# Full-array dummy matmuls between the attention matmuls of a transformer layer on eight cores

## The chip, the cores and the metric

The kernel runs on all 8 NeuronCores of one Trainium2 chip, one batch element per core, with no exchange between cores. The metric is the device time of the slowest core in microseconds (us). TensorE's clock is granted by a throttle: 1.2 GHz (shown as 0.50) or 2.4 GHz (shown as 1.00), and values between where a limit of the die steps in.

## The reference, cut to what matters

Eight sequences of 2048 tokens with 1024 features. Everything below is done for each of them.

```
xn   = layernorm(x)
q, k = xn @ Wq.T, xn @ Wk.T          # 16 heads of 16 features
v    = xn @ Wv.T                     # 16 heads of 64 features
f(z) = [1, z / 2, (z outer z) / (sqrt(2) * 4)]    # second-order Taylor map of exp
A    = tril(f(q) @ f(k).T)           # per head, 2048 x 2048
y    = A @ v
y    = y * rsqrt(mean(y * y) + 1e-5) * g          # per head
attn = y @ Wo.T
h    = gelu(xn @ ternary(W1).T + b1)
ffn  = h @ ternary(W2).T + b2
out  = x + attn + ffn
```

The kernel uses f(q).f(k) = 1 + s/4 + s*s/32 with s = q.k. That is (s / sqrt(32) + 4 / sqrt(32))**2 + 0.5, with SC = 1 / sqrt(32) and BI = 4 / sqrt(32), so that one square per score and a running sum of v (for the 0.5) do it.

## The kernel before, in words

The program has one hand-written instruction stream per engine and semaphores between them. Nothing is scheduled by a tool: the order in each stream is the order in the code.

The stages, in order. (1) To about 200 us: layernorm on DVE and ACT, transposes by DMA, and sums of |W1| and |W2| on ACT from tiles that POOL's queue loads (`p1st`, L289 to L299). (2) To about 297 us: the projections q, k and v (L682 to L704), 48 groups of 8 matmuls with full 128x128 weights. (3) From 317 to 857 us: attention. (4) From 902 us: the output projection (L780 to L792), ternary weights and the first FFN product (L795 to L805), and the second (L812 to L828).

Attention (L730 to L758) goes over 8 pairs of heads, `p`. Within a pair it takes 16 steps, `m`. Step m does two things on TensorE:

- the scores of the 128 keys of block m against all later queries, for the even head and then the odd one. The weights are `kh_ext` with 16 rows and 128 columns, the moving side `qh_ext`, at most 512 columns at a time (`strip_chunks`: four chunks per head in steps 0 to 3, then three, two, and one in steps 12 to 15). They go to the four PSUM banks `psS` in turn, and each waits until the chunk four back has been squared (L749).
- the values of step m - 1 (`emit_av`, L707 to L723). The weights are a 128x64 slice of `v_tm`, the moving side the squared scores in `A_buf`. The even head adds to partitions 0 to 63 of `psY`, the odd head to 64 to 127.

The sum of a pair stands in `psY`, four banks of 512 columns, one per 512 queries. Each bank is opened by a matmul with one row of zeros (L734) and closed by another (`close_b`, L726), bank b after the values of step 4b + 3. DVE then takes the bank to `y_pair` (L427).

ACT squares two of every three score chunks (L636). DVE takes the third with a scaling and a product (L453 and L457), and multiplies the diagonal block by a triangular mask (L468). At the start of pair p both engines also have the normalization of earlier pairs in their streams (`rms_vec`, L403 and L406, which waits for the transposed y of pair p - 1 from DMA; `rms_vec2`, `rms_sca`, `rms_sca2`), ahead of the squares of pair p.

POOL's stream after the 32 loads of `p1st` waits for the last transposed y (`sYTT`, L300) and then loads `wo_bf` and the FFN's weights. `u_sb` (176 to 184 KB of each partition) is used by the layernorm alone.

Of the kernel before, what the change touches and what calls it, by code (L numbers as in the profile page):

```python
# [9 lines left out]
BF16 = mybir.dt.bfloat16  # L10
# [9 lines left out]
NT = 16  # L20
# [7 lines left out]
def strip_chunks(m):  # L28
    t0 = 128 * m
    first_end = 512 * (m // 4) + 512  # L30
    out = [(t0, first_end - t0)]
    b = first_end
    while b < T:
        out.append((b, 512))
        b += 512
    return out


def build_program():
# [18 lines left out]
    def at(name, shape, dt, off_kb):  # L58
        return nc.alloc_sbuf_tensor_at(name, shape, dt,
                                       offset=SBUF_BASE + int(off_kb * KB))  # L60
# [19 lines left out]
    v_tm = at("v_tm", [128, NT, D], BF16, 128)  # L80
# [8 lines left out]
    kT = at("kT", [128, 2, T], BF16, 168)  # L89
    x_re = at("x_re", [128, 2, D], F32, 168)  # L90
    u_sb = at("u_sb", [128, 2, D], F32, 176)
    A_buf = at("A_buf", [128, 4, T], BF16, 112)
    ones_scan = at("ones_scan", [128, T], BF16, 184)
    y_pair = at("y_pair", [128, T], BF16, 184)
# [29 lines left out]
    psY = nc.alloc_psum_tensor("psY", [128, T], F32)  # L124
# [3 lines left out]
    def S(name):  # L128
        return ctx.enter_context(nc.semaphore(name))
# [16 lines left out]
    sXN = S("sXN"); dXNT = DS("dXNT")  # L146
    sPQ = S("sPQ"); sPE = S("sPE"); dVT = DS("dVT"); sCUM = S("sCUM")
    sEXT = S("sEXT"); sSC = S("sSC"); sPOLY = S("sPOLY"); sPOLYV = S("sPOLYV"); sDM = S("sDM")
    sAV = S("sAV"); sYB = S("sYB"); sYE = S("sYE"); sYT = S("sYT")
    dP1L = DS("dP1L"); sP1R = S("sP1R"); sTHR = S("sTHR")  # L150
    sRMa = S("sRMa"); sRMb = S("sRMb"); sRMc = S("sRMc"); sRMcS = S("sRMcS")
    sLNr = S("sLNr"); sLNrc = S("sLNrc"); sRMr = S("sRMr")
    sFV = S("sFV")
# [124 lines left out]
    def gp_stream(e):  # L278
        e.dma_start(out=wq_bf[:], in_=wqT_d.rearrange("(c p) f -> p c f", p=128)
                    ).then_inc(sW, 16)  # L280
        e.dma_start(out=wk_bf[:], in_=wkT_d.rearrange("(c p) f -> p c f", p=128)
                    ).then_inc(sW, 16)
        e.iota(u_sb[:, 0, 0:128], [[1, 128]], base=0, channel_multiplier=-1,
               allow_small_or_imprecise_dtypes=True).then_inc(sG0, 1)
        e.dma_start(out=wv_bf[:], in_=wvT_d.rearrange("(c p) f -> p c f", p=128)
                    ).then_inc(sWv, 16)
        w1v = w1T_d.rearrange("(c p) f -> p c f", p=128)
        w2v = w2T_d.rearrange("(c p) f -> p c f", p=128)
        for i in range(32):  # L289
            if i >= 2:  # L290
                e.wait_ge(sP1R, i - 1)
            if i < 16:
                src = w1v[:, i // 2, (i % 2) * T:(i % 2 + 1) * T]
            else:
                src = w2v[:, 2 * (i - 16):2 * (i - 16) + 2, :]
            dst = p1st[:, i % 2, :]
            if i >= 16:
                dst = dst.rearrange("p (a b) -> p a b", a=2, b=1024)
            dP1L.inc(e.dma_start(out=dst, in_=src), i)  # L299
        e.wait_ge(sYTT, 16 * KD)  # L300
        e.dma_start(out=wo_bf[:], in_=woT_d.rearrange("(c p) f -> p c f", p=128)
                    ).then_inc(sWOG, 16)
        e.dma_start(out=b2_bf[:], in_=b2_d).then_inc(sWOG, 16)
        e.wait_ge(sYE, 32)
        for u in range(16):
            c, hf = u // 2, u % 2
            if u >= 2:
                e.wait_ge(sW1T, u - 1)
            dW1L.inc(e.dma_start(out=wst[:, u % 2, :],
                                 in_=w1T_d[c * 128:(c + 1) * 128,  # L310
                                           hf * T:(hf + 1) * T]), u)
        e.wait_ge(sW1T, 16)
        for j in range(32):
            if j >= 2:
                e.wait_ge(sW2T, j - 1)
            dW2L.inc(e.dma_start(out=wst[:, j % 2, 0:D],
                                 in_=w2T_d[j * 128:(j + 1) * 128, :]), j)
            e.wait_ge(sW2T, j + 1)
            dW2S.inc(e.dma_start(out=w2t_scr[j], in_=w2tb[:, j % 2, :]), j)
        dOUT1.wait_all(e, NT)  # L320
        for t in (0, 1):
            dXRE.inc(e.dma_start(out=x_re[:, t, :],
                                 in_=x_d[t * 128:(t + 1) * 128, :]), t)
        for ts in range(NT):
            if ts + 2 < NT:
                tt = ts + 2
                e.wait_ge(sO2E, 2 * (tt - 1))
                dXRE.inc(e.dma_start(out=x_re[:, tt % 2, :],
                                     in_=x_d[tt * 128:(tt + 1) * 128, :]), tt)
            e.wait_ge(sO2E, 2 * (ts + 1))  # L330
            dOUT2.inc(e.dma_start(out=out_d[ts * 128:(ts + 1) * 128, :],
                                  in_=out_sb[:, ts % 2, :],
                                  accum_op=ALU.add), ts)
        dOUT1.wait_all(e, NT)
        dOUT2.wait_all(e, NT)
# [344 lines left out]
    def ten_stream(e):  # L680
        e.wait_ge(sW, 32)
        for i, (kind, a, b) in enumerate(proj):  # L682
# [9 lines left out]
            for c in range(KD):  # L692
# [6 lines left out]
                else:  # L699
# [3 lines left out]
                              stop=(c == KD - 1))  # L703
            mm.then_inc(sPQ, 1)  # L704
        e.wait_ge(sPE, 48)
        e.wait_ge(sCUM, 8)
        def emit_av(e, p, m):  # L707
            chs = strip_chunks(m)
            for hi, h in ((0, 2 * p), (1, 2 * p + 1)):
                gs = strip_of[(p, m, hi)]  # L710
                for ci, (t0, w) in enumerate(chs):
                    idx = poly_idx[(p, m, hi, ci)]
                    if ci == 0:
                        e.wait_ge(sDM, dm_of[(p, m, hi)] + 1)
                    elif owner[idx] == "S":
                        e.wait_ge(sPOLY, cntS[idx])
                    else:
                        e.wait_ge(sPOLYV, cntV[idx])
                    e.matmul(psY[64 * hi:64 * hi + 64, t0:t0 + w],  # L719
                             v_tm[:, m, h * E:(h + 1) * E],  # L720
                             A_buf[:, gs % 4, t0:t0 + w],
                             start=False, stop=False)
                e.sem_inc(sAV, 1)  # L723

        def close_b(e, p, b):
            e.matmul(psY[:, 512 * b:512 * (b + 1)], zrow_bf[:],  # L726
                     vTc[0:1, 0, 0:4, :], start=False,
                     stop=True).then_inc(sYB, 1)

        for p in range(8):  # L730
            for b in range(4):
                if p > 0:
                    e.wait_ge(sYE, 4 * (p - 1) + b + 1)
                e.matmul(psY[:, 512 * b:512 * (b + 1)], zrow_bf[:],  # L734
                         vTc[0:1, 0, 0:4, :], start=True, stop=False)
            for m in range(NT):
                chs = strip_chunks(m)
                for hi, h in ((0, 2 * p), (1, 2 * p + 1)):
                    if m == 0 and hi == 0:
                        e.wait_ge(sEXT, 64 * (p + 1))  # L740
                    for ci, (t0, w) in enumerate(chs):
                        idx = poly_idx[(p, m, hi, ci)]
                        if idx >= 4:
                            oidx = idx - 4
                            if owner[oidx] == "S":
                                e.wait_ge(sPOLY, cntS[oidx])
                            else:
                                e.wait_ge(sPOLYV, cntV[oidx])
                        e.matmul(psS[idx % 4][:, 0:w],  # L749
                                 kh_ext[:, hi, m * 128:(m + 1) * 128],  # L750
                                 qh_ext[:, hi, t0:t0 + w],
                                 start=True, stop=True).then_inc(sSC, 1)
                if m > 0:
                    emit_av(e, p, m - 1)
                    if (m - 1) % 4 == 3:
                        close_b(e, p, (m - 1) // 4)
            emit_av(e, p, NT - 1)
            close_b(e, p, 3)  # L758
# [5 lines left out]
                 stop=True).then_inc(sTHR, 1)  # L764
# [5 lines left out]
                 stop=True).then_inc(sTHR, 1)  # L770
# [9 lines left out]
        for t in range(NT):  # L780
            for dh in range(2):
# [4 lines left out]
                for c in range(KD):  # L786
                    e.matmul(ps, yT[:, c, t * 128:(t + 1) * 128],  # L787
                             wo_bf[:, c, dh * 512:(dh + 1) * 512],
                             start=(c == 0), stop=False)
                e.matmul(ps, ones1_bf[:],  # L790
                         b2_bf[0:1, dh * 512:(dh + 1) * 512],
                         start=False, stop=True).then_inc(sWO, 1)  # L792
        e.wait_ge(sW1T, 16)
        dXNT.wait_all(e, NT)
        for i in range(128):  # L795
# [4 lines left out]
            for c in range(KD):  # L800
# [3 lines left out]
                              start=(c == 0), stop=(c == KD - 1))  # L804
# [7 lines left out]
        for ts in range(NT):  # L812
            k = ts // 2
            e.wait_ge(dHGR.s[k % 2], 64 * (k // 2 + 1))
            for dh in range(2):
# [4 lines left out]
                for j in range(32):  # L820
                    if ts == 0 and dh == 0:
# [5 lines left out]
                                  start=(j == 0), stop=(j == 31))  # L827
                mm.then_inc(sO2, 1)  # L828

    with ctx:  # L830
        with nc.Block() as block:
            block.sync(sync_stream)
            block.tensor(ten_stream)
            block.vector(vec_stream)
            block.scalar(sca_stream)
            block.gpsimd(gp_stream)
# [29 lines left out]
```

## Time and profile before

| | us |
|---|---|
| median of 3 runs | 1590.81 (1587.48 to 1596.53) |
| the profiled execution | 1592.02 |
| its span on the slowest core (7) | 1590.5 |
| spans of the eight cores | 1570.9 to 1590.5 |
| busy on core 7: TensorE matmuls | 1067.5 |
| DVE | 567.8 |
| ACT | 533.0 |
| POOL | 92.9 |
| attention, first score matmul to last value matmul | 316.6 to 856.3 |

A matmul's busy time runs from its start to its modelled end and holds the drain of the array; matmuls overlap, so the time from one start to the next is shorter than the mean duration. The share of busy time is over stages with different limits, so each stage is read by itself. The columns x3, x8 count instructions that the view has merged; the idle time in brackets is that of the engine just before the row, with what ended it.

### The profile page before, as it was taken

The page shows a single profiled execution, that of the slowest core. Times are in us where ns is not written, and L with a number is a line of the kernel's source. Part 1 is how long each engine was busy: PE and PEld are TensorE (multiplying, and loading weights), DVE is VectorE, ACT ScalarE, POOL GpSimd, SP SyncE. Part 2 cuts the span into 40 slices and gives each one's busy share as a digit, 9 for nine tenths or more (in the row PEclk, how much of TensorE's full clock was granted, in tenths as well). Part 3 has the DMA queues.
Part 4 walks back from the last instruction along what each step waited for, and adds up shares of the span by engine and source line. Part 5 has one row for each costly group of instructions (what it writes and reads, how often), then busy time and mean ns, then how long its engine had stood idle before and what let it go on. Part 6 is the DMA issues. An engine that isn't in the chain of part 4 may idle for free.

```text
span 1590.5 us, 15881 instructions; the slowest of 8 cores (1570.9 to 1590.5 us)
## 1 busy us (share of the span) xinstructions
PE 1067.5 (67%) x4072; PEld 394.0 (25%) x4072; DVE 567.8 (36%) x1295; ACT 533.0 (34%) x886; POOL 92.9 (6%) x154
## 2 busy tenths in 40 slices
PE   0000199577969769696875394498889802999996
PEld 0000034222212112121221131243333301444442
DVE  1222102765555555565466343522222200101010
ACT  1554432154646556565655121133333300000000
POOL 1111100000000000000000000011111100011110
PEclk9999988655555555555555597799999955999998
DMA  9887911401010020101102784454455465465562
GB/s 185 257 267 250 255 27 35 79 1 21 1 21 10 12 34 1 34 1 34 30 5 40 183 280 178 152 167 150 160 162 163 156 169 145 106 176 142 138 157 49
DMA packets 154324, 176.17 MB, mean 111 GB/s; under 512 B 73856, under 2 KB 125056, under 8 KB 150144
## 3 DMA queue, kind: packets, MB, share of 16 engines
q0 software_dynamic: 24928, 97.53, 22.1%
q1 hardware_dynamic: 129312, 77.63, 18.9%
q8 instruction: 39, 0.64, 0.2%
q14 instruction: 45, 0.37, 0.1%
HBM read 119.56 MB, written 41.94 MB: 102 GB/s over the span
## 4 chain that ended last, share of the span: by engine, by line
PE 42%; DMA 33%; DVE 12%; issue 7%; SPq 2%; POOL 1%; ACT 1%; DVEq 0%; POOLq 0%; ACTq 0%
PE psS L749 13%; DMA wst<-w2T 10%; PE psY L719 9%; PE psS L823 7%; PE psS L702 6%; DMA p1st<-w1T 5%; DMA hg_ts<-hg_scr 4%; DMA xnT<-xn_tm 3%; DMA w_sb<-w2t_scr 3%; PE psY L823 3%; DMA y_tm<-y_pair 2%; PE psS L787 2%; DVE pv L453 2%; PE psY L787 2%; DVE jw2a L548 2%
## 5 line engine op out<-in xcount | busy, mean ns | idle before, releaser
L636 ACT ACTIVATE A_buf<-psS,consts 128x512 bf16<-128x512 f32 (+3 forms) x427 | 282.1, 712 | 254.6 <-PE psS L749 244.4
L749 PE MATMUL psS<-qh_ext,kh_ext 16*128 16x512 bf16 (+3 forms) x640 | 268.8, 552 | 114.1 <-DVE A_buf L457 87.5
L801 PE MATMUL psS<-xnT,w_sb 128*128 128x512 bf16 x1024 | 228.4, 381 | 70.3 <-DVE w_sb L512 39.1
L453 DVE TENSOR_SCALAR pv<-psS 128x512 bf16<-128x512 f32 (+3 forms) x213 | 129.6, 609 | 116.4 <-PE psS L749 109.8
L823 PE MATMUL psS<-w_sb,hg_ts 128*128 128x512 bf16 x512 | 116.2, 389 | 75.9 <-DMA hg_ts<-hg_scr 73.9
L719 PE MATMUL psY<-A_buf,v_tm 128*64 128x512 bf16 (+3 forms) x640 | 158.0, 565 | 6.5 <-DVE A_buf L468 5.7
L702 PE MATMUL psS<-xnT,wq_bf 128*128 128x512 bf16 x64 | 21.6, 511 | 195.7 <-DMA xnT<-xn_tm 195.7
L801 PEld LDWEIGHTS psS<-xnT,w_sb 128*128 128x128 bf16 x1024 | 98.1, 98 | 200.4 <-issue 89.7
L749 PEld LDWEIGHTS psS<-qh_ext,kh_ext 16*128 16x128 bf16 x640 | 66.5, 116 | 317.3 <-issue 313.5
L669 ACT ACTIVATE hgst<-psS,consts 128x512 bf16<-128x512 f32 x128 | 85.3, 686 | 174.4 <-DMA hg_scr<-hgst 108.2
L823 PE MATMUL psY<-w_sb,hg_ts 128*128 128x512 bf16 x512 | 111.8, 379 | 0.0
L576 ACT ACTIVATE ajunk<-p1st 128x2048 bf16<-128x2048 f32 x32 | 61.1, 1910 | 101.4 <-DMA p1st<-w1T 55.0
L548 DVE TENSOR_SCALAR jw2a<-wst,consts 128x1024 bf16<-128x1024 f32 x32 | 24.1, 753 | 195.7 <-DMA wst<-w2T 195.7
L457 DVE TENSOR_TENSOR A_buf<-pv 128x512 bf16<-128x512 bf16 (+3 forms) x213 | 82.0, 385 | 22.5 <-DVE pv L453 0.5
L823 PEld LDWEIGHTS psS<-w_sb,hg_ts 128*128 128x128 bf16 x512 | 50.7, 100 | 141.4 <-issue 85.5
L393 DVE TENSOR_TENSOR_SCAN vTc<-vTc,ones_scan 128x128 bf16<-128x128 bf16 x128 | 47.8, 451 | 85.9 <-DMA vTc<-v_tm 85.9
L719 PEld LDWEIGHTS psY<-A_buf,v_tm 128*64 128x64 bf16 x640 | 56.0, 146 | 88.6 <-issue 81.9
L538 DVE TENSOR_TENSOR out_sb<-psS,x_re 128x512 f32<-128x512 f32 x16 | 11.1, 692 | 175.5 <-PE psS L823 175.5
L702 PE MATMUL psS<-wv_bf,xnT 128*128 128x512 bf16 x256 | 66.2, 431 | 0.0
L823 PEld LDWEIGHTS psY<-w_sb,hg_ts 128*128 128x128 bf16 x512 | 50.1, 98 | 60.4
L702 PEld LDWEIGHTS psS<-xnT,wq_bf 128*128 128x128 bf16 x64 | 7.5, 122 | 209.3 <-issue 206.2
L468 DVE TENSOR_TENSOR A_buf<-A_buf,tril_bf 128x128 bf16<-128x128 bf16 x256 | 48.4, 220 | 9.1 <-ACT A_buf L636 7.0
(93 smaller groups left out, 645.1 us busy)
## 6 DMA issues: line engine op xcount, KB each, us to landing
p1st<-w1T POOLq DMA_DIRECT2D x16, 1024.0 KB, 7.4
p1st<-w2T POOLq DMA_DIRECT2D x16, 1024.0 KB, 7.9
wst<-w1T POOLq DMA_DIRECT2D x16, 1024.0 KB, 8.2
wst<-w2T POOLq DMA_DIRECT2D x32, 512.0 KB, 4.8
hg_scr<-hgst SPq DMA_DIRECT2D x128, 128.0 KB, 2.6
hg_ts<-hg_scr SPq DMA_DIRECT2D x32, 512.0 KB, 8.2
x_roll<-x SPq DMA_DIRECT2D x16, 512.0 KB, 7.9
out<-out_sb SPq DMA_DIRECT2D x16, 512.0 KB, 4.1
```

Source lines behind the costliest of these rows:

```text
L453: pub(e.tensor_scalar(pv[:, slot, 0:w], psS[idx % 4][:, 0:w], SC, BI, ALU.mult, ALU.add))
L457: e.tensor_tensor(A_buf[:, gs % 4, t0:t0 + w], pv[:, slot, 0:w], pv[:, slot, 0:w], ALU.mult).then_inc(sPOLYV, 1)
L548: pub(e.tensor_single_scalar(jw2a[:, j % 2, :], src, cc(C_T2), ALU.is_gt))
L576: e.activation(ajunk[:], p1st[:, i % 2, :], AF.Abs, accum_out=cc(col)).then_inc(sP1R, 1)
L636: e.activation(A_buf[:, gs % 4, t0:t0 + w], psS[idx % 4][:, 0:w], AF.Square, bias=cc(C_CBI), scale=cc(C_CSC)).then_inc(sPOLY, 1)
L669: e.activation(hgst[:, i % 2, :], ps[:], AF.Gelu, bias=consts[:, C_B1 + j:C_B1 + j + 1]).then_inc(sHGs, 1)
L702: mm = e.matmul(ps[:], lhsT, rhs, start=(c == 0), stop=(c == KD - 1))
L719: e.matmul(psY[64 * hi:64 * hi + 64, t0:t0 + w], v_tm[:, m, h * E:(h + 1) * E], A_buf[:, gs % 4, t0:t0 + w], start=False, stop=False)
L749: e.matmul(psS[idx % 4][:, 0:w], kh_ext[:, hi, m * 128:(m + 1) * 128], qh_ext[:, hi, t0:t0 + w], start=True, stop=True).then_inc(sSC, 1)
L787: e.matmul(ps, yT[:, c, t * 128:(t + 1) * 128], wo_bf[:, c, dh * 512:(dh + 1) * 512], start=(c == 0), stop=False)
L801: mm = e.matmul(ps[:], w12_sb[:, c * FF + j * 128:c * FF + j * 128 + 128], xnT[:, 4 * tb:4 * tb + 4, c, :], start=(c == 0), stop=(c == KD ...
L823: mm = e.matmul(ps, hg_ts[:, k % 2, j, (ts % 2) * 128:(ts % 2) * 128 + 128], w12_sb[:, j * D + dh * 512:j * D + (dh + 1) * 512], start=(j ...
```

## The change

512 more matmuls are put into the attention stage, with weights `zlhs` of 128x128 zeros and 512 columns of `v_tm` as the moving side. They add zero to the last bank of `psY`, which is open through the whole pair. One stands behind each head's scores in a step, and one behind each head's values. POOL fills `zlhs` once, in the place of `u_sb`, after the layernorm; TensorE waits for it once ahead of the first pair.

```diff
+    zlhs = at("zlhs", [128, 128], BF16, 176)
...
-    dP1L = DS("dP1L"); sP1R = S("sP1R"); sTHR = S("sTHR")
+    dP1L = DS("dP1L"); sP1R = S("sP1R"); sTHR = S("sTHR"); sZL = S("sZL")
...
             dP1L.inc(e.dma_start(out=dst, in_=src), i)
+        e.wait_ge(sXN, NT)
+        e.memset(zlhs[:], 0.0).then_inc(sZL, 1)
         e.wait_ge(sYTT, 16 * KD)
...
+        def dummy_mm(e):
+            e.matmul(psY[:, 1536:2048], zlhs[:], v_tm[:, 0, 0:512],
+                     start=False, stop=False)
+
         def emit_av(e, p, m):
...
                 e.sem_inc(sAV, 1)
+                dummy_mm(e)
...
+        e.wait_ge(sZL, 1)
         for p in range(8):
...
                                  start=True, stop=True).then_inc(sSC, 1)
+                    dummy_mm(e)
                 if m > 0:
                     emit_av(e, p, m - 1)
```

TensorE, step 1 of the first pair, before. L749 are scores, L719 values.

```order
L749 MATMUL psS<-qh_ext,kh_ext 128x384
L749 MATMUL psS<-qh_ext,kh_ext 128x512 x3
L749 MATMUL psS<-qh_ext,kh_ext 128x384
L749 MATMUL psS<-qh_ext,kh_ext 128x512 x3
L719 MATMUL psY<-A_buf,v_tm 64x512 x8
```

The same step after the change. L711 is the dummy; the scores are now L758 and the values L726.

```order
L758 MATMUL psS<-qh_ext,kh_ext 128x384
L758 MATMUL psS<-qh_ext,kh_ext 128x512 x3
L711 MATMUL psY<-v_tm,zlhs 128x512
L758 MATMUL psS<-qh_ext,kh_ext 128x384
L758 MATMUL psS<-qh_ext,kh_ext 128x512 x3
L711 MATMUL psY<-v_tm,zlhs 128x512
L726 MATMUL psY<-A_buf,v_tm 64x512 x4
L711 MATMUL psY<-v_tm,zlhs 128x512
L726 MATMUL psY<-A_buf,v_tm 64x512 x4
L711 MATMUL psY<-v_tm,zlhs 128x512
```

Nothing has changed places; what ran as three blocks is now cut into eight pieces, and the values of the two heads (eight in a row before) stand apart.

TensorE, the end of the first pair before: step 15 (two scores of 128 columns), its values, and the closing of the last bank.

```order
L749 MATMUL psS<-qh_ext,kh_ext 128x128 x2
L719 MATMUL psY<-A_buf,v_tm 64x256 x2
L719 MATMUL psY<-A_buf,v_tm 64x128 x2
L726 MATMUL psY<-vTc,zrow_bf 128x512
```

After the change, from the first score of step 15 on:

```order
L758 MATMUL psS<-qh_ext,kh_ext 128x128
L711 MATMUL psY<-v_tm,zlhs 128x512
L758 MATMUL psS<-qh_ext,kh_ext 128x128
L711 MATMUL psY<-v_tm,zlhs 128x512
L726 MATMUL psY<-A_buf,v_tm 64x256
L711 MATMUL psY<-v_tm,zlhs 128x512
L726 MATMUL psY<-A_buf,v_tm 64x256
```

The number of dummies per step is the same at every m, while scores and values get shorter, so here most columns are those of dummies.

## Rows read from the trace of the kernel before

**Rows 1.** The cores: span and mean granted clock.

```profile
core 7: 1590.5 us, clock 0.756
```

**Rows 2.** The page, part 2: granted clock in 40 slices of the span, in tenths.

```profile
PEclk9999988655555555555555597799999955999998
```

**Rows 3.** Windows: stretch, us, busy (count) by engine, granted clock, DMA share, GB/s.

```profile
583.40:654.40 71.00, 55.08 (x169) 16.11 (x169) 41.29 (x111) 39.27 (x72) 0.00 (x0) 0.50 0.12 19
...
sum 540.00, PE 436.78 PEld 126.58 DVE 319.30 ACT 303.29 POOL 0.00; mean PE 54.60 PEld 15.82 DVE 39.91 ACT 37.91 POOL 0.00
```

**Rows 4.** The same view of pair 4: step 0, step 1, steps 2 to 15.

```profile
583.40:598.24 14.84, 3.50 (x8) 0.99 (x9) 8.64 (x26) 2.73 (x6) 0.00 (x0) 0.50 0.45 72
598.24:604.40 6.16, 5.92 (x17) 1.75 (x16) 4.64 (x12) 4.58 (x7) 0.00 (x0) 0.50 0.00 0
604.40:650.60 46.20, 43.41 (x141) 12.89 (x141) 27.32 (x73) 28.96 (x48) 0.00 (x0) 0.50 0.01 2
```

**Rows 5.** Timeline of TensorE, 582 to 600: start, us, what, count, idle before.

```profile
583.43 1.86 PE L749 MATMUL psS<-qh_ext,kh_ext 16*128 16x512 bf16 x4 [0.81 <-DMA kh_ext<-kT]
596.61 3.92 PE L749 MATMUL psS<-qh_ext,kh_ext 16*128 16x512 bf16 x8 [11.32 <-DVE A_buf L457]
```

**Rows 6.** Waits in attention, 316 to 860: us in total, times, longest.

```profile
PE psS L749 <- DVE A_buf L457: 87.5, 36, 11.3
...
DVE ysq L403 <- DMA y_tm<-y_pair: 44.0, 7, 7.0
...
PE psY L719 <- DVE A_buf L468: 5.7, 13, 0.7
```

**Rows 7.** Timeline of TensorE, pair 4, steps 1 to 5.

```profile
602.30 2.19 PE L719 MATMUL psY<-A_buf,v_tm 128*64 128x512 bf16 x8
604.42 2.44 PE L749 MATMUL psS<-qh_ext,kh_ext 16*128 16x256 bf16 x6
607.14 1.01 PE L749 MATMUL psS<-qh_ext,kh_ext 16*128 16x512 bf16 x2 [0.27 <-DVE A_buf L457]
...
617.76 0.58 PE L749 MATMUL psS<-qh_ext,kh_ext 16*128 16x512 bf16 x1 [0.20 <-DVE A_buf L457]
618.27 1.87 PE L719 MATMUL psY<-A_buf,v_tm 128*64 128x128 bf16 x8
```

**Rows 8.** Groups by shape in attention: busy, mean ns, idle before.

```profile
L719 PE MATMUL psY<-A_buf,v_tm 128*64 128x512 bf16 x448 | 127.0, 632 | 0.0
...
L719 PE MATMUL psY<-A_buf,v_tm 128*64 128x384 bf16 x64 | 20.6, 515 | 2.3 <-DVE A_buf L468 2.3
...
L719 PE MATMUL psY<-A_buf,v_tm 128*64 128x128 bf16 x64 | 14.4, 303 | 3.5 <-DVE A_buf L468 2.9
```

**Rows 9.** Timeline of TensorE in the output projection: full tiles and bias rows.

```profile
908.54 0.38 PE L790 MATMUL psS<-b_bf,ones_bf 1*128 1x512 bf16 x1
908.86 1.90 PE L787 MATMUL psY<-wo_bf,yT 128*128 128x512 bf16 x8
910.69 0.38 PE L790 MATMUL psY<-b_bf,ones_bf 1*128 1x512 bf16 x1
```

**Rows 10.** Groups by shape of ACT and DVE in attention.

```profile
L636 ACT ACTIVATE A_buf<-psS,consts 128x512 bf16<-128x512 f32 x301 | 220.9, 776 | 185.4 <-PE psS L749 180.8 <-PEq L723 3.4
...
L453 DVE TENSOR_SCALAR pv<-psS 128x512 bf16<-128x512 f32 x147 | 101.4, 689 | 89.5 <-PE psS L749 83.3 <-PEq L723 4.8
L457 DVE TENSOR_TENSOR A_buf<-pv 128x512 bf16<-128x512 bf16 x147 | 62.5, 425 | 15.6 <-DVE pv L453 0.5
```

**Rows 11.** Windows of TensorE alone: stretch, us, busy (count), granted clock, DMA, GB/s.

```profile
205.00:210.00 5.00, 3.89 (x10) 0.50 0.08 15
210.00:215.00 5.00, 5.00 (x23) 0.91 0.00 0
290.00:300.00 10.00, 8.35 (x32) 0.80 0.09 18
300.00:310.00 10.00, 0.00 (x0) 0.50 0.84 162
```

## The prediction, made before the changed kernel had run

> **What bounds the kernel now.** I began with the cores and the row of granted clock. Core 7 is the slowest, and the others lie within 1.3% of it [rows 1]. The clock digits show 5 (of 10) in every slice from about 300 to 890 us [rows 2]: the whole attention stage runs TensorE at 1.2 GHz. Next I cut the attention stage by head pair. The eight pairs take 540.0 us, 67.5 each; TensorE is busy 436.8 us of it, DVE 319.3 and ACT 303.3, and DMA does next to nothing [rows 3]. Then I cut one pair into its steps m (one step is the score matmuls of 128 keys for two heads, and the value matmuls of the step before). Step 0 lasts 14.8 us and TensorE works 3.5 of them; step 1 has it busy 5.92 of 6.16 us, and the rest of the pair 43.4 of 46.2 [rows 4]. The reason for step 0 is a wait of 11.3 us, on DVE's square of a score chunk [rows 5], because DVE sits behind the normalization of the pair before, which waits up to 7.0 us for a transposing DMA [rows 6]. So each pair is one fixed wait of some 11 us, which TensorE's speed does not touch, and 15 steps in which TensorE, at 1.2 GHz, is the bound. In those steps a wait for DVE is 0.2 to 0.3 us now and then [rows 7].
>
> Two more things must be read from the timeline before the change can be priced. First, four 512-column score matmuls take 1.86 us with 0.58 for the last alone [rows 5], so one follows the next by (1.86 - 0.58) / 3 = 0.427 us, which is 512 columns at 1.2 GHz. Second, eight value matmuls of 512 columns take 2.19 us [rows 7]. One after the other they would take 7 x 0.427 + 0.63 = 3.62. They use 64 columns of the array each, the even head the left half and the odd head the right, and the two halves run side by side: 4 x 0.427 + 0.28 + some drain. The other section in these rows, with 1664 columns per head, takes 1.87 and would take 2.97 in series: 1.10 saved, and 1664 / 1.2 - 0.28 us gives 1.11. So a section with n columns per head saves n / 1.2 GHz - 0.28 us.
>
> The Trainium skill (TensorE: Matmul & The Clock Gate, the part "What overlaps and what doesn't") says that matmuls start and end strictly in program order, and only weight loads overlap. By that rule the odd head's four could not begin beside the even head's, and the loss of pairing priced below (80 us) would be nothing: 1876 instead of 1956. The 2.19 us of the row is not to be had in that order, so here the measurement decides.
>
> **The change part by part.** It adds 512 dummy matmuls (8 pairs x 16 steps x 4): 128x128 zero weights, 512 columns, added onto bank 3 of psY. They stand after each head's scores and after each head's values.
>
> (a) Their own time. At 1.2 GHz 512 x 0.427 = 218.6 us. One per pair, behind the first head's scores of step 0, lies in the 11 us wait: 8 x 0.43 = 3.4 off. That leaves 215. None of the others is covered, since in steps 1 to 15 TensorE is the bound.
>
> (b) Lost pairing. The dummy between the even and the odd head's values fills all columns of the array and stands in order between them, so the odd head can't start until it is through. The value matmuls have 448 x 512 + 64 x (384 + 256 + 128) = 278,528 columns [rows 8] (the 256-column group counts 64 like its two neighbours), of which half is per head: 139,264 / 1.2 = 116.1 us, less 128 sections x 0.28 = 35.8. That costs 80 us. The bound below is 0, if the halves somehow still overlap; above it is 116.
>
> (c) Changes of tile shape. After a full-tile matmul, one of a single row starts 908.86 - 908.54 = 0.32 us from the next full one, where 512 columns take 0.217 at full clock ((1.90 - 0.38) / 7); so a change costs 0.10 us, and as much on the way in: 910.69 - 908.86 = 1.83 for eight, where 8 x 0.217 is 1.73 [rows 9]. From values to scores it is 604.42 - (602.30 + 0.28 + 4 x 0.427) = 0.13 us [rows 7]. The kernel before changes shape twice a step, the new one eight times: scores, dummy, scores, dummy, values, dummy, values, dummy. Over 128 steps that is 768 more, at 0.11: 84 us. The change between the dummy's tile and the 128x64 one is not in this trace; if it is free, only two more per step cost, 28 us. If each costs 0.15 it is 115. I take 84, since every change of shape that the rows show costs 0.10 to 0.13.
>
> (d) Waits that the dummies fill. TensorE waits 87.5 us in 36 waits for DVE's squares [rows 6]. Eight of them are the long ones at the pairs' starts; the other 28 lie in steps 1 to 15 and are some 0.3 us each [rows 7], 9 us. Another 5.7 us go to the masked diagonal block [rows 6]. About 15 us are swallowed. Bounds 0 and 15.
>
> (e) The weights' memset on POOL and the wait for the last normalized tile. Both lie at about 200 us, after the weight-sum loads were issued and long before the first score matmul at 316 us. Behind it in POOL's queue stands only the load of wo, which waits for the last transposed y near 883 us. If that cover were gone, the price would be one memset, under 1 us. TensorE's one added wait is for the same memset: nothing.
>
> (f) Outside attention nothing moves. ACT and DVE get more time per step than they need: a step of eight 512-column chunks is 5.3 ACT squares of 0.776 = 4.1 us, or 2.7 DVE pairs of 0.689 + 0.425 = 3.0 us [rows 10], against 9 us of TensorE.
>
> Sum at 1.2 GHz: 215 + 80 + 84 - 15 = +364 us, on the profiled execution's 1592.0 (its span 1590.5; the median of the runs is 1590.8, 0.1% lower): **1956 us**. Cross-check on one step: step 1 has 3840 score, 4096 value and 2048 dummy columns, 9984 / 1.2 = 8.3 us, and eight changes, 0.9: 9.2 us against 6.16 [rows 4]. Ends: low 28 for (c), and the full 15: 308, so about 1900; high 115 for (c) and nothing for (d), 410: 2002.
>
> **Whether the clock rises decides the rest.** What the trace shows: 43.4 of 46.2 us busy with scores on 16 rows and values on 64 columns, and a granted clock of 0.50 throughout [rows 4]. When 128x128 matmuls come in a dense row the clock goes to 1.00 soon after (3.89 of 5 us busy at 0.50, then 0.91 in the next 5 us); it is 0.50 in the first stretch without any matmul [rows 11]. So dense full tiles bring it up and the thin tiles of attention don't. The new stream is a mix: in step 1, 2048 of 9984 columns are full tiles, in the middle of a pair a third, with the other matmuls as thin as before, and the pair still begins with 11 us of wait, which would drop the clock again. Nothing in the rows has the clock come up in such a mix, and I forecast that it stays at 0.50, except perhaps for a few us at a pair's end, where the dummies are most of the columns.
>
> The Trainium skill (same page, "Why this matters for your kernels") asks only that TensorE be kept busy without long gaps for the full clock. By it attention would be at full clock already, after step 0; the trace has 0.50 in 46 us that are 94% busy, so it does not hold for such tiles. What it would mean for the dummies is the second rival.
>
> **Rivals.**
> 1. The clock comes up in step 1 or 2 and stays to the pair's end (11%). 99,328 columns per pair in steps 1 to 15 are 194 x 512, at 0.217: 42.1 us. 125 changes at 0.10: 12.5. Step 0 with its last dummy 15.2, the pair's edge 3.3: 73.1 us per pair against 67.5, +45 us in all, and step 1 still at 1.2 GHz, +4.2 x 8 = 34: about 1671. For it: 128x128 tiles now stand at every half step. Against: rows 4 and 11 as above. If it were cut to 0.81, as the cores' limit did to the projections (0.80 in the 10 us to 300 us [rows 11]), some 80 us more.
> 2. The clock goes up and down within each pair (13%): half way, (1956 + 1671) / 2 = 1813.
> 3. Faster (3%). The full clock holds from step 0 and a change of shape beside a full tile hides: 42.1 + 15 + 3.3 = 60.4 us per pair against 67.5, 8 x 7.1 = 57 less: 1535. The point where it turns is (67.5 - 60.4) / 125 = 0.057 us per change at full clock; the rows have 0.10 at that clock, which is what speaks against it. The chance that all this lands within 0.5% (8 us) of before, about the least that can be told from no change here, is 2%.
>
> That the change does not do what it says, raise the clock, is the forecast itself (71%). It reads: all cost, no gain, since even at full clock the dummies and the lost pairing eat what the clock gives.
>
> **How the numbers follow.** The time is that of the forecast, 1956; its own range is 1900 to 2002. With the middle case a part of the swing must be in: 1800 to 2002 leaves out the full-clock cases (14%, with half of the swing some 20%). Slower by over 0.5%: 71 + 13 + 11 = 95%; within 0.5%: 2%; faster: 3%.
>
> **What would show it.** Step by step in the new profile: granted clock 0.50 in every stretch of attention; a pair at some 113 us instead of 67.5; eight value matmuls as two sections of four, 1.7 us each with a dummy between them and no overlap; 0.10 to 0.14 us between a dummy and its neighbours; the wait in step 0 still about 11 us; everything after attention the same length, about 365 us later. It is wrong if the clock row shows 9 in those slices, or if the two heads' values still overlap.

## The result, and the profile after

| | before | after |
|---|---|---|
| median of 10 runs, us | 1592.7 | 1799.3 |
| ratio, 95% interval | | 1.126 (1.121 to 1.131) |
| profiled execution, span of its slowest core | 1590.5 | 1774.9 (core 4) |
| attention, first score to last value | 540.0 | 717.4 |

The change costs 207 us by the medians, 13%. The ratio leaves out executions in a slower state of the chip, in which the cores of one die show a lower clock, and by it the cost is 200 us. The forecast was 1956 us, and the measured time lies just below the low end of its range (1800). The second rival, a clock that goes up and down, had 1813 us and 13% of the chance. The profiled execution of after is the fastest of its ten (1776.8 us), so the traces differ by 184 us and the medians by 207.

Of the 184 us between the traces, 177 are in attention; the stage begins 5 us later, and what follows it is 2 us longer (735.9 us from the last value on, 733.9 before). The windows view gives the whole stage and everything from the output projection on (columns: stretch, us, busy and count of PE, PEld, DVE, ACT, POOL, granted clock, DMA share, GB/s); after:

```profile
321.60:1039.00 717.40, 607.97 (x1815) 170.70 (x1851) 320.33 (x866) 303.17 (x514) 0.00 (x0) 0.73 0.06 11
1091.00:1774.90 683.90, 518.39 (x2292) 222.52 (x2318) 142.01 (x171) 104.10 (x160) 65.31 (x109) 0.91 0.54 157
```

Attention grew from 540.0 [rows 3] to 717.4 us, with the busy time of DVE and ACT unchanged (319 and 303 us before). The second row, the rest of the kernel, takes 684 us against 688.5 before. The clock is the news: 0.73 on average in attention, where it was 0.50. With two levels that means 0.46 of the stage, some 330 us, at 2.4 GHz. The page's row of the clock, where before had 5 in every slice of attention [rows 2]:

```profile
PEclk9999999596656677876687877959999995699998
```

The same view by pair shows that the swing is not even (pairs 1, 4 and 6; before, 67.5 us each [rows 3]):

```profile
403.70:506.00 102.30, 90.13 (x228) 23.07 (x233) 38.98 (x94) 35.03 (x54) 0.00 (x0) 0.60 0.04 8
...
690.20:774.40 84.20, 68.02 (x229) 20.54 (x233) 41.54 (x111) 38.52 (x71) 0.00 (x0) 0.82 0.11 16
...
870.10:953.40 83.30, 69.78 (x229) 20.53 (x233) 38.48 (x109) 40.16 (x71) 0.00 (x0) 0.79 0.09 17
```

The eight pairs run the same instructions and take 82 to 102 us. What differs is the clock. In steps 3 to 7 of pair 1 it turns over within each step. Stretches of 2 us show it (PE, clock, DMA share, GB/s); by the timeline, the first and the fourth are scores and their dummies for the most part, the second, third and last values and theirs:

```profile
439.00:441.00 2.00, 1.70 (x6) 0.94 0.00 0
441.00:443.00 2.00, 2.00 (x6) 0.50 0.00 0
443.00:445.00 2.00, 2.00 (x7) 0.71 0.00 0
445.00:447.00 2.00, 1.68 (x7) 1.00 0.00 0
447.00:449.00 2.00, 1.63 (x4) 0.65 0.00 0
449.00:451.00 2.00, 2.00 (x5) 0.50 0.00 0
```

From step 8 on it settled at one level to the pair's end: at 0.50 in pair 1, at 1.00 in pair 6. Those two are not the only courses. In pair 5 the clock lies at 0.50 in the second half too, and comes up near the end:

```profile
820.00:850.00 30.00, 29.53 (x67) 0.50 0.00 1
852.00:866.00 14.00, 13.53 (x50) 0.94 0.01 1
```

The eight cores have 64 pairs. In 45 the clock is at 1.00 for the last 20 us or more, in 12 it comes up as in pair 5, in 7 it stays at 0.50 to the end as in pair 1.

So the same step can be read at both levels. Step 8 (and the closing of bank 1) and the steps 9 to 15, first in pair 1, then in pair 6:

```profile
463.20:469.90 6.70, 6.70 (x17) 1.39 (x17) 1.48 (x4) 2.22 (x3) 0.00 (x0) 0.50 0.01 2
469.90:499.00 29.10, 28.63 (x63) 5.81 (x62) 9.36 (x26) 7.70 (x12) 0.00 (x0) 0.50 0.00 1
927.10:930.90 3.80, 3.55 (x15) 1.09 (x16) 2.51 (x6) 1.45 (x2) 0.00 (x0) 1.00 0.01 2
930.90:948.00 17.10, 16.84 (x64) 5.03 (x63) 8.59 (x26) 7.62 (x12) 0.00 (x0) 1.00 0.00 1
```

The timeline of TensorE in step 8 of pair 1 (start, us, line, what, count), to set beside [rows 7]:

```profile
463.17 1.03 PE L758 MATMUL psS<-qh_ext,kh_ext 16*128 16x512 bf16 x2
464.13 0.61 PE L711 MATMUL psY<-v_tm,zlhs 128*128 128x512 bf16 x1
464.67 1.03 PE L758 MATMUL psS<-qh_ext,kh_ext 16*128 16x512 bf16 x2
465.63 0.61 PE L711 MATMUL psY<-v_tm,zlhs 128*128 128x512 bf16 x1
466.17 1.17 PE L726 MATMUL psY<-A_buf,v_tm 128*64 128x128 bf16 x3
467.27 0.61 PE L711 MATMUL psY<-v_tm,zlhs 128*128 128x512 bf16 x1
467.81 1.17 PE L726 MATMUL psY<-A_buf,v_tm 128*64 128x128 bf16 x3
468.91 0.61 PE L711 MATMUL psY<-v_tm,zlhs 128*128 128x512 bf16 x1
```

The two heads' values (1152 columns each) begin 467.81 - 466.17 = 1.64 us apart, with the dummy between them: no overlap is left. Two scores take 2 x 0.427 = 0.854, and the dummy starts 0.96 after the first of them, so the change of shape costs 0.11; from values to dummy it is 1.10 - 0.96 = 0.14.

### The profile page after: what moved, and what is told of

Read it like the earlier page. It is cut to its first block, busy times and chain, and to the rows that moved or that the text cites. A ratio compares the mean times of both kernels' runs of the same rounds, so it can differ in the third digit from the quotient of the medians.

```text
span 1774.9 us, 16839 instructions; the slowest of 8 cores (1736.5 to 1774.9 us)
## 1 busy us (share of the span) xinstructions
PE 1225.5 (69%) x4515; PEld 435.4 (25%) x4584; DVE 569.4 (32%) x1295; ACT 532.8 (30%) x886; POOL 93.8 (5%) x155
## 4 chain that ended last, share of the span: by engine, by line
PE 48%; DMA 30%; DVE 10%; issue 7%; ACT 2%; SPq 1%; POOL 1%; DVEq 0%; POOLq 0%; ACTq 0%
PE psY L726 11%; DMA wst<-w2T 9%; PE psY L711 9%; PE psS L758 8%; PE psS L833 6%; DMA p1st<-w1T 5%; PE psS L705 4%; DMA xnT<-xn_tm 4%; PE psY L833 4%; DMA w_sb<-w2t_scr 3%; DMA hg_ts<-hg_scr 2%; DMA y_tm<-y_pair 2%; PE psS L797 2%; PE psY L797 2%; DVE pv L456 1%
## 5 line engine op out<-in xcount | busy, mean ns | idle before, releaser
L758 PE MATMUL psS<-qh_ext,kh_ext 16*128 16x512 bf16 (+3 forms) x640 | 210.7, 416 | 116.0 <-DVE A_buf L460 85.9
L726 PE MATMUL psY<-A_buf,v_tm 128*64 128x512 bf16 (+3 forms) x640 | 225.1, 464 | 8.7 <-issue 4.8
L711 PE MATMUL psY<-v_tm,zlhs 128*128 128x512 bf16 x476 | 219.8, 462 | 0.0
L758 PEld LDWEIGHTS psS<-qh_ext,kh_ext 16*128 16x128 bf16 x640 | 52.8, 98 | 224.1 <-issue 215.1
L711 PEld LDWEIGHTS psY<-v_tm,zlhs 128*128 128x128 bf16 x512 | 50.5, 99 | 223.1 <-issue 217.4
L726 PEld LDWEIGHTS psY<-A_buf,v_tm 128*64 128x64 bf16 x640 | 64.3, 130 | 101.7 <-issue 95.3
```

What stands on the lines that cost most here:

```text
L711: e.matmul(psY[:, 1536:2048], zlhs[:], v_tm[:, 0, 0:512], start=False, stop=False)
L726: e.matmul(psY[64 * hi:64 * hi + 64, t0:t0 + w], v_tm[:, m, h * E:(h + 1) * E], A_buf[:, gs % 4, t0:t0 + w], start=False, stop=False)
L758: e.matmul(psS[idx % 4][:, 0:w], kh_ext[:, hi, m * 128:(m + 1) * 128], qh_ext[:, hi, t0:t0 + w], start=True, stop=True).then_inc(sSC, 1)
```

## The experiments

Each was timed beside the kernel before on the same chip. The medians of before were 1604.6 us beside the pairing kept, the one-column, the thin and the padded run, and 1598.8 beside the other four; so kernels are compared by their ratios to before. The windows of attention below are of the slowest core and begin 2 to 4 us after its first score. Theory A: the dummies' own full tiles bring the clock up. Theory B: it is the two heads' values, which run one after the other now.

**Pairing kept.** Both value dummies behind the odd head.

```diff
             for hi, h in ((0, 2 * p), (1, 2 * p + 1)):
                 ...
                 e.sem_inc(sAV, 1)
-                dummy_mm(e)
+            dummy_mm(e)
+            dummy_mm(e)
```

> The kernel after, but both value dummies of a step stand behind the odd head's values (even values, odd values, dummy, dummy), so that the two heads' values can run side by side again. Still 512 dummies. Theory A, the dummies' own full tiles bring the clock up: the granted clock swings as in the kernel after (mean 0.82 to 0.85 over the span), and the time falls by the pairing (80 us at 1.2 GHz, 36 at 2.4, say 55) and by 256 changes of tile shape at 0.11 (28): about 1715 us. Theory B, the clock came up because the values of the two heads, now one after the other, keep all 128 rows of the array at work for longer: with the pairing back the clock is mostly at 0.50 in attention, and the time is 1592 + 215 + 56 - 15 = about 1850 us.

Measured 1806.1 us, ratio 1.127 (1.117 to 1.136): no faster than the kernel after. The pairing is back (eight values in 1.93 us, then two dummies), and most of the clock is gone. Timeline of TensorE, then attention in the windows view:

```profile
705.31 1.93 PE L726 MATMUL psY<-A_buf,v_tm 128*64 128x512 bf16 x8
707.17 1.03 PE L711 MATMUL psY<-v_tm,zlhs 128*128 128x512 bf16 x2
708.14 1.67 PE L759 MATMUL psS<-qh_ext,kh_ext 16*128 16x256 bf16 x4
```

```profile
334.00:1061.00 727.00, 652.51 (x1842) 142.02 (x1842) 320.10 (x857) 308.48 (x510) 0.00 (x0) 0.53 0.06 11
```

0.53 on average, against 0.73, with the same 512 dummies. So the dummies alone, theory A, don't explain the clock of the kernel after. The time lies between the two forecasts and nearer to B's 1850. Over the whole span the eight cores have 0.73 to 0.78, where the kernel after has 0.82 to 0.85 and before 0.74 to 0.77.

The full clock is not out of reach here, though. It came up in the second half of 8 of the 64 pairs and held to their end; the others end at 0.50. Pair 2 of the same core, and the same part of pair 3:

```profile
565.00:589.00 24.00, 23.74 (x114) 1.00 0.01 3
655.00:680.00 25.00, 25.00 (x66) 0.50 0.00 0
```

One thing more was changed by this edit: the two value dummies now stand back to back, where the kernel after spreads them. No run moves the dummies and leaves the values as they are, so how much of the difference is the values' and how much the spacing's is not shown.

**Dummies of one column.**

```diff
-            e.matmul(psY[:, 1536:2048], zlhs[:], v_tm[:, 0, 0:512],
+            e.matmul(psY[:, 1536:1537], zlhs[:], v_tm[:, 0, 0:1],
```

> The kernel after with dummies of 1 column in place of 512: the same order, the same changes of tile shape and the same separation of the two heads' values, but no time of their own. If the clock stays at 0.50 (theory A, it needs the dummies' columns): 1592 + 80 (pairing) + 84 (changes of shape) - 10 = 1746 us. Theory B: the values one after the other bring the clock up in part of each pair: below 1720 us, with stretches at 1.00 in the first steps of a pair.

Measured 1760.9 us, ratio 1.096 (1.088 to 1.105). That is 156 us over before; terms (b) and (c) with 10 us of waits filled gave 154. Attention:

```profile
327.00:1022.00 695.00, 605.92 (x1845) 187.62 (x1845) 319.14 (x859) 302.43 (x511) 0.00 (x0) 0.52 0.07 12
```

With the values parted but almost nothing in the dummies the clock is at 0.52, so theory B alone fails too. The run also prices the parting and the changes of shape by themselves (nearly so, as the clock was a little above 0.50): 512 matmuls that compute one column each cost 10%.

**Thin dummies.** 16 rows in place of 128, 512 columns.

```diff
-            e.matmul(psY[:, 1536:2048], zlhs[:], v_tm[:, 0, 0:512],
+            e.matmul(psY[:, 1536:2048], zlhs[0:16, :], v_tm[0:16, 0, 0:512],
```

> The kernel after with dummies on 16 rows (16x128 weights, 512 columns), as thin as the scores. They cost the same time and part the values, but they change the tile shape only beside values (256 more changes, not 768). Theory A, full-tile dummies raise the clock: it stays at 0.50 and the time is 1592 + 215 + 80 + 31 - 15 = 1903 us. Theory B: part of each pair at the full clock, 1830 us or less.

Measured 1892.8 us, ratio 1.179 (1.170 to 1.188), 288 us over before where 311 was expected for a clock at 0.50.

```profile
330.00:1159.00 829.00, 753.50 (x1844) 208.39 (x1845) 319.80 (x857) 305.61 (x510) 0.00 (x0) 0.52 0.05 10
```

The same columns in the same places as the kernel after, and values parted as there, but thin tiles: 0.52. In this order of work it takes full tiles.

**Dummies behind the values only.** 256 of them; the ones behind the scores are gone.

```diff
                                  start=True, stop=True).then_inc(sSC, 1)
-                    dummy_mm(e)
```

> The kernel after without the dummies behind the scores: 256 dummies, only behind each head's values (values, dummy, values, dummy). If the clock stayed at 0.50: 1592 + 109 (dummies) + 80 (pairing) + 42 (three more changes of shape per step) - 15 = 1808 us. If the part that brings the clock up is the drawn-out value section with its dummies, the clock swings as in the kernel after, and with half the dummies the time is well below it: about 1700 us. At the full clock from step 1 on it would be 1592 - 8 x 5 = 1550 us.

Measured 1777.9 us, ratio 1.111 (1.108 to 1.114).

```profile
321.00:1040.00 719.00, 615.12 (x1589) 161.35 (x1589) 316.99 (x859) 298.21 (x511) 0.00 (x0) 0.59 0.07 11
```

Neither forecast met: 78 us over the one for a swinging clock, 30 under the cold one. The mean clock is 0.59. Half the dummies save their own time and give up more than half of the time at the full clock (0.18 of the stage is left, some 130 us against 330), so the total moves by 1% only. The dummies behind the scores have a part in the clock as well.

**Dummies in the wait only.** 32 full-tile dummies per pair behind the first four scores, nothing in the steps.

```diff
                 e.sem_inc(sAV, 1)
-                dummy_mm(e)
...
-                    dummy_mm(e)
+                    if m == 0 and hi == 0:
+                        for _ in range(32):
+                            dummy_mm(e)
```

> The kernel before with 32 full-tile dummies per pair, all behind the first four scores of step 0, where TensorE waits 10 to 11 us for DVE; nothing between scores and values later on. They should take 32 x 0.427 = 13.7 us at 1.2 GHz, or about 9 if the clock comes up on the way. If the clock, once up, holds over the thin tiles of the steps: attention at 1.00, a pair about 57 us, 1510 us in all. If it falls back as soon as the dummies end: 1592 plus 0 to 3 us per pair for what sticks out of the wait, 1592 to 1616 us.

Measured 1602.9 us, ratio 1.002 (0.999 to 1.005): no change that can be told. Timeline of TensorE at the start of pair 4 and, below it, the granted clock of the stretches:

```profile
584.70 1.86 PE L757 MATMUL psS<-qh_ext,kh_ext 16*128 16x512 bf16 x4 [1.46 <-DMA kh_ext<-kT]
586.50 9.16 PE L711 MATMUL psY<-v_tm,zlhs 128*128 128x512 bf16 x32
597.35 0.80 PE L757 MATMUL psS<-qh_ext,kh_ext 16*128 16x512 bf16 x3 [1.69 <-DVE A_buf L460]
```

```profile
586.50:597.35 10.85, 9.16 (x34) 0.80 0.44 82
597.35:602.60 5.25, 4.00 (x12) 0.85 0.00 0
602.60:610.00 7.40, 7.12 (x25) 0.50 0.00 0
610.00:650.00 40.00, 37.64 (x123) 0.50 0.01 1
```

The dummies fit into the wait of [rows 5] and bring the clock up for nothing. It lasts until about 602 us, still in step 1; then the scores and values of the kernel before let it drop and it stays at 0.50. Bringing the clock up is not enough here; the work itself has to keep it.

**Scores on 128 rows, no dummies.** The operands lie on 128 partitions, zero below row 16. The columns and their order are those of before.

```diff
-    kh_ext = at("kh_ext", [16, 2, T], BF16, 80)
+    kh_ext = at("kh_ext", [128, 2, T], BF16, 80)
-    qh_ext = at("qh_ext", [16, 2, T], BF16, 192)
+    qh_ext = at("qh_ext", [128, 2, T], BF16, 192)
...
+        e.memset(kh_ext[:], 0.0).then_inc(sPD, 1)
+        e.memset(qh_ext[:], 0.0).then_inc(sPD, 1)
...
+        e.wait_ge(sPD, 2)
...
-                e.dma_start(out=qh_ext[:, h % 2, :],
+                e.dma_start(out=qh_ext[0:16, h % 2, :],
```

> No dummies at all: the kernel before, with the scores' operands laid out on 128 partitions, rows 16 to 127 zero, so that every score matmul is a full 128x128 tile at the same number of columns; two memsets on POOL at about 200 us are added. If it is full tiles at work, zero or not, that bring the clock up: attention at 1.00 from step 1 or 2 of each pair; steps then bound by ACT (4.1 us where 8 chunks are squared) and not by TensorE, a pair about 57 us in place of 67.5, so 1592 - 84 = about 1510 us. If rows of zeros don't count for the clock: 0.50 throughout and 1593 us, no change.

Measured 1521.2 us, ratio 0.948 (0.942 to 0.955): 5% faster than before and, by the two ratios, 16% faster than the change under study.

```profile
327.00:784.00 457.00, 308.75 (x1313) 119.82 (x1335) 312.78 (x860) 296.36 (x512) 0.00 (x0) 0.84 0.10 18
```

In pair 2 the clock is 0.55 from 442 to 453 us, in the wait and the scores behind it, and 1.00 from 453 on, in the steps, and a pair takes 57 to 60 us. Steps are now held by the squares, as the timeline of pair 2 shows: waits for DVE and ACT in each step, where before they came now and then.

```profile
454.85 0.93 PE L752 MATMUL psS<-qh_ext,kh_ext 128*128 128x256 bf16 x4
456.21 0.54 PE L752 MATMUL psS<-qh_ext,kh_ext 128*128 128x256 bf16 x2 [0.43 <-DVE A_buf L460]
457.04 0.68 PE L752 MATMUL psS<-qh_ext,kh_ext 128*128 128x512 bf16 x2 [0.29 <-ACT A_buf L639]
457.65 1.48 PE L722 MATMUL psY<-A_buf,v_tm 128*64 128x384 bf16 x8
```

**Padded scores and the 512 dummies.** Both edits together.

> Both together: scores on 128 rows (zeros below row 16), and the 512 dummies of the kernel after. The clock should be at 1.00 from step 1 or 2 of each pair, so this shows what the dummies cost at the full clock. Per pair 99,328 columns at 0.217 per 512 = 42.1 us, 62 changes of tile shape (only beside values now) at 0.10 = 6.2, step 0 and edge 18.5, step 1 in part at 1.2 GHz 3: 70 us against 67.5 before, so 1592 + 20 = about 1610 us, some 90 us over the padded scores alone. If the step were bound by ACT and DVE there, it would stay near the padded kernel's time, 1521 to 1540.

Measured 1635.1 us, ratio 1.022 (1.019 to 1.026).

```profile
334.00:906.00 572.00, 461.98 (x1844) 158.07 (x1843) 316.35 (x859) 297.78 (x512) 0.00 (x0) 0.90 0.08 14
```

This is the change with the clock up (0.90, and 0.84 without the dummies), and with fewer changes of tile shape, since the scores now have the dummies' shape. Taken each against before on its own chip, the two runs are 36 us over and 83 under, so the dummies cost some 120 us (90 expected). Against before the whole is still slower. The claim that even the full clock would not pay for them is borne out, with the clock brought up by other means: the first rival had 79 us over before, less 63 changes of shape per pair at 0.10 (50 us) is 29, and the run has 36.

**Padded scores and the dummies in the wait.**

> Scores on 128 rows and the 32 dummies in the wait of step 0, no others: the clock should be up when step 1 begins. With the padded scores alone steps 1 and 2 of each pair lose 1 to 2 us to the slow clock: 8 to 16 us less than that kernel, 1505 to 1513 us. If step 1 is bound by ACT and DVE anyway, or the dummies stick out of the wait: no difference, 1521 us.

Measured 1519.6 us, ratio 0.951 (0.948 to 0.955): no difference from the padded scores alone (0.948). The mean clock of attention is 0.91 in place of 0.84, and the time does not move. In pair 2 the eleven scores from the end of the wait to the first values take 4.9 us without the dummies (448.50 to 453.36, at 0.50 for the most part, with one wait of 0.42) and 5.1 with them (447.70 to 452.77, with three waits of 0.25 to 0.32 for DVE and ACT): what the clock gives goes into waits for the squares. And it did not hold: from 453 to 455 us it was at 0.50. This was the second forecast, 1521.

## Why the prediction was wrong

The step that failed is "I forecast that it stays at 0.50". Attention ran 0.46 of its time at the full clock. The sum for 1.2 GHz alone puts attention at 540 + 364 = 904 us; it took 717 in the trace, so some 330 us at 2.4 GHz gave back about 187.

The forecast had one exception, "a few us at a pair's end, where the dummies are most of the columns". It was right in place and too small: in 57 of the 64 pairs the last 10 us are at 1.00, in 45 the last 20 us or more.

Why the step failed. I had priced the parting of the two heads' values as a loss of 80 us, and left the new stream otherwise "as thin as before" when I asked about the clock. But the change does two things at once: it puts in full tiles, and it draws the value matmuls out to nearly twice their length (eight in 2.19 us before, two sections of 1.6 to 1.9 us now). The runs show that the clock comes up with both and hardly with one: full dummies and paired values 0.53, parted values with one-column dummies 0.52, with thin ones 0.52, both together 0.73. That the drawn-out values, and not the spacing of the dummies, make the difference to the first of these is argued and not shown. The rows that I argued from [rows 4, 11] held neither state between thin and dense, so 71% for "stays at 0.50" was more than they could carry, and 13% for the swing was too little. The swing's 1813 us lies within 14 us of the result, but it was the midpoint of two other sums and no working of the swing, so that it came so near is luck.

The parts, by the prediction's own steps:

- (a) to (c), the cost at 1.2 GHz, came out as priced. Step 8 has 6912 columns: 5.76 us and eight changes at 0.11 make 6.64; it took 6.70 in pair 1. The one-column run gives (b) and (c) 156 us where 154 was forecast. The thin run, with fewer changes of shape, gives the three together 288 us where 311 was expected, with a few per cent of its time at the full clock. The change of shape between dummy and values, not in the trace of before, costs 0.14, so it is no cheaper than the others.
- At 2.4 GHz the same step is 6912 columns at 0.217 per 512, 2.93, and 8 x 0.10: 3.73. It took 3.80 in pair 6. The first rival's pair of 73 us plus 4 for a slow step 1 was not seen whole, since on this core the clock swung in the first half of every pair; the best were 82 to 84.
- (d) was put at 15 us of waits filled. TensorE's waits for the squares and the mask were 93.2 us before [rows 6]; they are 74.7 in the thin run and 84.2 in the one-column run, at a clock near 0.50, but 94.2 in the kernel after. At 1.2 GHz the term holds; with part of the stage at 2.4 GHz nothing of it is left.
- (e), (f) and the fixed wait of step 0 stood as forecast: the wait for DVE is still 11.2 us at its longest, the part after attention is within 2 us of before, and DVE and ACT wait for TensorE (rows below).
- The Trainium skill (TensorE: Matmul & The Clock Gate, "What overlaps and what doesn't") has matmuls start and end strictly in program order. The prediction took this to rule out all overlap of the two heads; that goes too far, since in that order the odd head's first could still run beside the even head's last. The same page of the Trainium skill ("Why this matters for your kernels") has small matmuls on different column groups run at the same time. The trace of before agrees with that and does not keep the order. The even head's four values stand ahead of the odd head's four, and they use the same columns, so in that order the second could not start less than 0.427 us after the first. Yet the second starts 0.30 us after the first (two narrow windows of the timeline, at 602.3 and at 603.0, each with the matmuls then at work):

```profile
602.30 0.63 PE L719 MATMUL psY<-A_buf,v_tm 128*64 128x512 bf16 x1
602.60 1.03 PE L719 MATMUL psY<-A_buf,v_tm 128*64 128x512 bf16 x3
```

The one-column run agrees that the overlap was real: it costs 156 us where the changes of shape alone would make 84 - 10 = 74, so the parting has 82, priced at 80.

The waits view of attention after, for (d) to (f):

```profile
ACT A_buf L639 <- PE psS L758: 431.1, 186, 20.1
DVE pv L456 <- PE psS L758: 235.1, 135, 5.0
...
PE psS L758 <- DVE A_buf L460: 85.9, 32, 11.2
```

The numbers are us in total, times, longest: ACT waits 431 us for scores, and TensorE's own wait for DVE's squares is 85.9 where it was 87.5 us [rows 6].

What stays open is why, of equal pairs, some lie at the low clock after step 7 and others at the full one. All cores show it, in different pairs (0.60 to 0.82 by pair in the rows above), the run with the pairing kept shows it too, and no run here varied only the point in time at which a pair starts. So the mean clock of a kernel, 0.73 or 0.53, depends on how many of its pairs took which course; it is no level that the work holds.

## What to carry to other kernels

A matmul that only keeps the clock up is paid three times: in its own columns, in the changes of tile shape around it, and in the overlap that it breaks between neighbours on different column halves. Before adding one, ask whether the work itself can be laid out on full tiles at the same number of columns, as the zero-padded scores were: that took the clock up here for two memsets and gave 5%. And when an edit both adds work and alters how the old work runs, judge the clock by the new stream as a whole, not by the tiles that stayed the same.

## What the runs showed of the hardware that was not expected

- Rows of zeros count. Scores padded to 128 rows, 112 of them zero in both operands, ran attention at a mean granted clock of 0.84 (1.00 in the steps), against 0.50 with 16 rows and the same columns.
- A clock that has been brought up does not hold by itself: after 32 dense full tiles it was at 0.85 on average for the next 5.25 us of thin work and at 0.50 for the 47 us behind that.
- Within one kernel the same instructions ran at either level, step 8 in 6.70 us at 0.50 and in 3.80 at 1.00, and the pairs of one core differed by 20 us for it. With the pairing kept, 8 of 64 pairs ended at 1.00 and 56 at 0.50.
- Two groups of 64-column matmuls on different halves ran beside each other, eight in 2.19 us, with one start 0.30 us after the other; a full-width matmul between the groups ended that (1.64 us from one group of 1152 columns to the next).
